# Two heads at once on half the rows: the 16-head attention of a transformer megakernel, and its layer norms

## What was changed

In attention 2 each pair of heads shares a tile of 128 rows without padding; the even head's matmuls use rows 0 to 63 of the array, the odd head's rows 64 to 127, each pair into two PSUM banks. Values become the stationary operand (64 columns, two column tiles), probabilities move, so the output comes out already turned; the sums come from a matmul with ones, and DVE inverts a 128x512 tile of sums per half (eight heads). The turning matmuls and ACT's copies of them go. All six projections of a sequence go through one bank. x's two norms become one by algebra (slope and eps). In all layer norms POOL's power is cut into eight instructions of four columns; and in four of the stages the statistics are taken at the end of the stage before, right after x is updated.

```diff
+def take_stats(core, b):
+    return core.nc.vector.bn_stats(core.ln_stat[:, ds(b * 6, 6)], core.x[:, ds(b * P, P)]).then_inc(core.ln_sems[0], 1)
+def layernorm(core, src, start, dst_t, t_scale=None, t_bias=None, taken=False, twice=False, buffers=None):
...
+    def dve_stats(v):
         for s, value in start:
             v.wait_ge(s, value)
+        if taken:
+            return
         with v.Fori(0, G) as g:
...
+    def dve_normalise(v):
         with v.Fori(0, G) as g:
+            v.wait_ge(rstd_done.sem, rstd_done.at(g, 1))
             for b in range(GB):
...
+                v.wait_ge(turned.sem, turned.at(g, b // 2 - 1))
+                nc.vector.tensor_scalar(xn[:, b * P:(b + 1) * P], src[:, ds((g * GB + b) * P, P)],
+                                        mean[:, ds(g * GB + b, 1)], rstd[:, ds(g * GB + b, 1)],
+                                        ALU.subtract, ALU.mult).then_inc(xn_done.sem, 1)
...
     def pool(p):
         p.wait_ge(var_done, n + 1)
-        nc.gpsimd.tensor_tensor(rstd, moments[:, 3 * B:4 * B], core.neg_half, ALU.pow).then_inc(rstd_done, 1)
...
+        for g in range(G):
+            cols = slice(g * GB, (g + 1) * GB)
+            nc.gpsimd.tensor_tensor(rstd[:, cols], var[:, cols], core.neg_half[:, cols], ALU.pow) \
+                .then_inc(rstd_done.sem, 1)
...
+        def stats(g, b):
+            v.wait_ge(xd.sem, xd.at(g, b + 1))
+            take_stats(core, g * GB + b)
...
             if b:
                 update(g, b - 1)
+                stats(g, b - 1)
...
                 nc.vector.tensor_tensor(xs, xs, bank[2 + half][:, 0:2 * P], ALU.add).then_inc(xd.sem, 1)
+                v.wait_ge(xd.sem, xd.at(g, half + 1))
+                for b in (2 * half, 2 * half + 1):
+                    take_stats(core, g * GB + b)
...
-    kT2 = arena.take(2 * TILES * GT).rearrange("p (s n) -> p s n", s=2)
+    kT = arena.take(TILES * GT)
     cT = arena.take(GT)
-    vaug = arena.take(GB * H * E1).rearrange("p (b h e) -> p b h e", b=GB, h=H)
+    v_rows = arena.take(GB * H * DH)
+    ones = arena.take(DH)
...
-    pT = [arena.take(GT) for _ in range(2)]
-    rsum = arena.take(2 * 4)
-    ao, aoT = [arena.take(H * DH) for _ in range(2)], arena.take(H * DH)
-    turned = (bank[6], bank[1])
+    pT = [[arena.take(GT) for _ in range(2)] for _ in range(2)]
+    rsum = arena.take(GT)
+    aoT = arena.take(H * DH)
+    nat_bank, turned_bank = (bank[0], bank[6]), (bank[2], bank[3])
+    Q0, K0, Q1, K1, V0, V1 = range(6)
...
+    ln_x, x_done = layernorm(core, x, start, dst_t=xnT, t_scale=lnp[:, 2:3], t_bias=lnp[:, 3:4], taken=True, twice=True)
     ln_ctx, ctx_done = layernorm(core, nat_buf, [(ctx_in, 16), (w_in, 48)] + start, dst_t=cnT,
-                                 t_scale=lnp[:, 0:1], t_bias=lnp[:, 1:2])
-    ln_x, x_done = layernorm(core, x, [ctx_done], dst_natural=nat_buf)
-    ln_xx, xx_done = layernorm(core, nat_buf, [x_done], dst_t=xnT, t_scale=lnp[:, 2:3], t_bias=lnp[:, 3:4])
+                                 t_scale=lnp[:, 0:1], t_bias=lnp[:, 1:2],
+                                 buffers=(qT[:, 0:6 * B], qT[:, 6 * B:10 * B], qT[:, 10 * B:11 * B]))
...
-        nc.gpsimd.memset(kT2.rearrange("p s n -> p (s n)"), 0.0).then_inc(set_, 1)
-        for f in (ln_ctx, ln_x, ln_xx):
+        for f in (ln_x, ln_ctx):
...
     def dve(v):
-        for f in (ln_ctx, ln_x, ln_xx):
-            f["dve"](v)
-        v.wait_ge(set_, 4)
+        ln_x["dve_stats"](v)
+        ln_x["dve_moments"](v)
+        ln_ctx["dve_stats"](v)
+        ln_ctx["dve_moments"](v)
+        ln_x["dve_normalise"](v)
+        ln_ctx["dve_normalise"](v)
...
+        def row_max(g, b, half):
+            n = nm[:, b % 2 * H:b % 2 * H + H].rearrange("p (t s) -> p t s", s=2)
+            v.wait_ge(nat.sem, nat.at(g, 4 * b + 2 * half + 2))
+            for part in range(2):
+                nc.vector.tensor_reduce(n[:, half * 4:half * 4 + 4, part],
+                                        nat_bank[part].rearrange("p (t k) -> p t k", t=4),
+                                        X, ALU.max, negate=True).then_inc(mx.sem, 1)
...
+        def normalise(g, b, half, c):
+            v.wait_ge(av.sem, av.at(g, 4 * b + 2 * half + 2))
+            c.link(nc.vector.reciprocal(rsum, bank[5]))
+            v.wait_ge(yd.sem, yd.at(g, b))
+            nc.vector.tensor_tensor(aoT[:, half * GT:(half + 1) * GT], bank[4], rsum, ALU.mult).then_inc(aon.sem, 1)
...
         def step(g, b, c):
-            for q in range(QUADS):
-                if more(g, b + 2) and q < 2:
-                    scale_q(g, b + 2, q)
-                if more(g, b + 1):
-                    row_max(g, b + 1, q)
-                if more(g, b + 1) and q == 3:
-                    split_max(g, b + 1, c)
-                if q:
-                    normalise(g, b, q - 1, c)
+            if more(g, b + 1):
+                row_max(g, b + 1, 0)
+                scale_q(g, b + 1, 1)
+            if b:
+                normalise(g, b - 1, 1, c)
+            if more(g, b + 1):
+                row_max(g, b + 1, 1)
+                split_max(g, b + 1, c)
             if b:
                 update(g, b - 1)
-            normalise(g, b, QUADS - 1, c)
+            if more(g, b + 2):
+                scale_q(g, b + 2, 0)
+            normalise(g, b, 0, c)
...
+        def natural(g, b, half):
+            t.wait_ge(qd.sem, qd.at(g, 2 * b + 1 + half))
+            t.wait_ge(kvc.sem, kvc.at(g, 4 * b + 1 + half))
+            t.wait_ge(mx.sem, mx.at(g, 4 * b + 2 * half))
+            for i in range(4):
+                at = columns(half * 4 + i, b)
+                for part in range(2):
+                    ins = nc.tensor.matmul(nat_bank[part][:, i * P:(i + 1) * P], qT[rows(part), at], kT[rows(part), at],
+                                           start=True, stop=True)
+                    if i == 3:
+                        ins.then_inc(nat.sem, 1)
...
+        def turned_scores(g, b, half):
+            t.wait_ge(nmc.sem, nmc.at(g, b + 1))
+            t.wait_ge(ex.sem, ex.at(g, 4 * b + 2 * half))
+            for i in range(4):
+                at = columns(half * 4 + i, b)
+                for part in range(2):
+                    nc.tensor.matmul(turned_bank[part][:, i * P:(i + 1) * P], kT[rows(part), at], qT[rows(part), at],
+                                     start=True, stop=False)
+                for part in range(2):
+                    h = 2 * (half * 4 + i) + part
+                    ins = nc.tensor.matmul(turned_bank[part][:, i * P:(i + 1) * P],
+                                           core.sel_head[rows(part), h * P:(h + 1) * P], nmT[b % 2][rows(part), :],
+                                           start=False, stop=True)
+                    if i == 3:
+                        ins.then_inc(st.sem, 1)
...
-            elif k < 4:
-                t.wait_ge(qd.sem, qd.at(g, 2 * b + k - 1))
+            if k == Q0:
+                t.wait_ge(kvc.sem, kvc.at(g, 4 * b))
+            elif k == K0:
+                t.wait_ge(qd.sem, qd.at(g, 2 * b + 1))
+            elif k == Q1:
+                t.wait_ge(kvc.sem, kvc.at(g, 4 * b + 1))
+            elif k == K1:
+                t.wait_ge(qd.sem, qd.at(g, 2 * b + 2))
...
-                src, wt = (xnT, wq) if k < 2 else (cnT, wk)
+                t.wait_ge(kvc.sem, kvc.at(g, 4 * b + 3))
+            if k in (V0, V1):
+                t.wait_ge(ct.sem, ct.at(g, b + 1))
+                ins = nc.tensor.matmul(bank[1], cT[:, b % GB * P:(b % GB + 1) * P],
+                                       wv[:, (k == V1) * GT:((k == V1) + 1) * GT], start=True, stop=True)
+            else:
...
+        def weigh(g, b, half):
+            t.wait_ge(ex.sem, ex.at(g, 4 * b + 2 * half + 2))
+            t.wait_ge(kvc.sem, kvc.at(g, 4 * b + 4))
+            t.wait_ge(aon.sem, aon.at(g, 2 * b + half))
+            for i in range(4):
+                for part in range(2):
+                    at = b % GB * H * DH + (2 * (half * 4 + i) + part) * DH
+                    nc.tensor.matmul(bank[4][rows(part), i * P:(i + 1) * P], v_rows[:, at:at + DH],
+                                     pT[half][part][:, i * P:(i + 1) * P], start=True, stop=True)
+            for part in range(2):
+                nc.tensor.matmul(bank[5][rows(part), :], ones, pT[half][part], start=True, stop=True).then_inc(av.sem, 1)
...
         def step(g, b):
...
+            turned_scores(g, b, 0)
+            if more(g, b + 1):
+                natural(g, b + 1, 0)
+                project(g, b + 1, Q1)
+            if b:
+                weigh(g, b - 1, 1)
+            if more(g, b + 1):
+                project(g, b + 1, K1)
+            turned_scores(g, b, 1)
+            if more(g, b + 1):
+                natural(g, b + 1, 1)
+                project(g, b + 1, V0)
+            if b:
+                project_out(g, b - 1, 0)
+            if more(g, b + 1):
+                project(g, b + 1, V1)
+            if b:
+                project_out(g, b - 1, 1)
```

(184 more changed lines are left out.)

129 lines of the change are left out of this document (46 added, 83 removed).

## The computation

```python
DIM = 128
HEADS = 16
DIM_HEAD = 64
INNER = HEADS * DIM_HEAD            # 1024
EPS = 1e-05
mu = jnp.mean(x, axis=-1, keepdims=True)
var = jnp.mean(jnp.square(x - mu), axis=-1, keepdims=True)
return (x - mu) * jax.lax.rsqrt(var + EPS) * w + b
```

## Baseline

| what | value |
|---|---|
| time, median of 3 runs | 3254.7 us (3253.61 to 3267.28) |
| time of the profiled execution | 3260.13 us |
| its span | 3258.3 us |
| PE / DVE / ACT / POOL busy | 70% / 49% / 36% / 29% |
| mean granted clock of TensorE | 0.832 |
| attention 0, its loop | about 56 to 342 us |
| attention 2, its layer norms | about 1265 to 1355 us |
| attention 2, its main loop | 1376 to 2045 us, 32 sequences |
| each of the three layer norm passes of attention 2: start of its POOL instruction | 1277.71, 1307.64, 1335.70 us |

### One profiled run, no edit

The page is one execution under the profiler, slowest core; times in us unless marked ns, Lnnn a source line. Parts: engine busy times, 40 slices in busy tenths (PEclk is TensorE's granted clock), DMA queues, the critical chain, the costliest instruction groups (busy, mean ns, idle before and its releaser), DMA issues.

```text
span 3258.3 us, 75665 instructions
## 1 busy us (share of the span) xinstructions
PE 2278.9 (70%) x24776; PEld 1912.2 (59%) x24777; DVE 1586.0 (49%) x4604; ACT 1186.7 (36%) x2283; POOL 959.4 (29%) x1100
## 2 busy tenths in 40 slices
PE   3999478888872892499999999569432316777770
PEld 2666367887872471288888888446222213766660
DVE  3656557776775235543434343433456562222225
ACT  2333157776762341233333333122212212434430
POOL 1111200000006263100000000323157774677771
PEclk9999678998985996699999999589555557998985
DMA  1000000000012122000000000320211133333326
GB/s 75 1 0 1 22 12 15 15 15 13 15 42 96 42 80 62 1 1 0 0 0 0 0 0 1 131 52 22 100 36 47 48 85 89 104 97 96 99 68 232
DMA packets 123041, 147.71 MB, mean 45 GB/s; under 512 B 27199, under 2 KB 103547, under 8 KB 121147
## 3 DMA queue, kind: packets, MB, share of 16 engines
q1 hardware_dynamic: 97779, 98.63, 10.4%
q0 software_dynamic: 25088, 46.59, 4.3%
HBM read 90.24 MB, written 59.36 MB: 46 GB/s over the span
## 4 chain that ended last, share of the span: by engine, by line
PE 46%; issue 16%; DVE 15%; POOL 10%; ACT 5%; DMA 4%; SPq 2%; DVEq 1%; POOLq 0%; ACTq 0%
POOL m_sorted_x L1992 5%; PE psum L1393 5%; POOL m_y L2015 4%; PE psum L1346 4%; PE psum L1321 3%; PE psum L1379 3%; PE psum L818 3%; PE psum L836 3%; PE psum L2139 2%; PE psum L2145 2%; PE psum L1370 2%; PE psum L2165 2%; ACT scratch L925 2%; PE psum L1350 2%; DMA m_y<-xnT,scratch 1%
## 5 line engine op out<-in xcount | busy, mean ns | idle before, releaser
L1992 POOL DMA_INDIRECT m_sorted_x<-scratch x352 | 343.2, 975 | 127.9 <-issue 101.4
L925 ACT ACTIVATE scratch<-psum 128x1024 bf16<-128x1024 f32 x320 | 322.9, 1049 | 25.6 <-PE psum L818 24.6
L2461 DVE COPY scratch<-psum 88x512 f32<-88x512 f32 (+2 forms) x156 | 107.3, 688 | 421.9 <-PE psum L2152 415.5
L2015 POOL DMA_INDIRECT m_y<-xnT,scratch x224 | 220.2, 983 | 229.3 <-ACT xnT L2257 163.4
L818 PE MATMUL psum<-scratch 128*128 128x128 bf16 x2560 | 212.8, 230 | 66.6 <-ACT scratch L925 50.4
L2145 PE MATMUL psum<-scratch,xnT 128*128 x784 | 190.2, 388 | 93.4 <-issue 62.3
L836 PE MATMUL psum<-scratch 128*128 128x32 bf16 x7680 | 245.8, 178 | 0.1
L836 PEld LDWEIGHTS psum<-scratch 128*128 128x128 bf16 x7680 | 231.6, 97 | 0.2 <-ACT scratch L925 0.2
L2015 POOL DMA_INDIRECT m_y<-scratch x200 | 196.6, 983 | 96.4 <-issue 56.5
L250 PE MATMUL psum<-consts,ln_xn 128*128 128x128 f32 x192 | 61.1, 458 | 221.8 <-DVE ln_xn L223 206.8
L818 PEld LDWEIGHTS psum<-scratch 128*128 128x128 bf16 x2560 | 165.9, 103 | 84.8 <-ACT scratch L925 56.1
(11 more groups left out here) (344 smaller groups left out, 5351.3 us busy)
## 6 DMA issues: line engine op xcount, KB each, us to landing
scratch<-m_sorted_x SPq DMA_DIRECT2D x432, 65.0 KB, 1.8
scratch<-m_y SPq DMA_DIRECT2D x16, 1024.0 KB, 5.8
scratch<-in_m_up SPq DMA_DIRECT2D x1, 5808.0 KB
m_sorted_x<-scratch POOLq DMA_INDIRECT x352, 2.3
m_sorted_x<-in_m_pad SPq DMA_DIRECT2D x83, 65.0 KB, 2.5
scratch<-scratch SPq DMA_DIRECT2D x32, 168.0 KB, 2.5
scratch<-in_ctx SPq DMA_DIRECT2D x2, 2048.0 KB, 11.2
scratch<-m_y SPq DMA_DIRECT2D x16, 256.0 KB, 3.0
```

The lines of the kernel that those rows point to most:

```text
L925: nc.scalar.activation(oh[n % 4], places_at[n % 2], ACT.Relu).then_inc(rla.sem, 1)
L1992: nc.gpsimd.indirect_dma_start(out=sorted_x, out_offset=bass.IndirectOffsetOnAxis(ap=index[i][:, n:n + 1], axis=0), in_=staged[i][:, n * R ...
L2015: nc.gpsimd.indirect_dma_start(out=y_rows, out_offset=bass.IndirectOffsetOnAxis(ap=y_index[q][:, i:i + 1], axis=0), in_=ys[q % RING][:, i ...
L2461: nc.vector.tensor_copy(hTs[u % 2][0:rows], bank[6 + u % 2][0:rows, :]).then_inc(hc.sem, 1)
```

## A guess before measuring

TensorE was taken to bound attention 2's loop: 2.9 us less a sequence, 93 us over 32, plus 82 us net from layer norms and statistics, gave 3255 - 93 - 82 = 3080 us, range 3030 to 3125.

## Timing with the edit

The edit saved 5.1% of the run time.

| | before | after |
|---|---|---|
| time, median | 3254.7 us | 3090.1 us (3084.21 to 3094.51, 8 runs) |
| ratio to before | | 0.9489 (95% interval 0.9475 to 0.9503) |
| span of the profiled execution | 3258.3 us | 3090.2 us |
| TensorE's mean granted clock | 0.832 | 0.823 |

The account below looks back on a forecast made before the run.

Parts of the forecast that it names:

- TensorE sets the pace: Attention 2's loop: TensorE bounds it, busy 576.67 of 587.96 us over 28 sequences, so work taken off it shortens the time.
- The strongest fear: Attention 2's loop: TensorE, two long reciprocals and the single bank run in series, 24 us a sequence, 3269 us; slower 0.02.
- turned scores: Attention 2's loop: turned scores with their maxima take 2.6 us less per sequence.
- natural scores: Attention 2's loop: natural scores take 1.5 us less per sequence.
- turning: Attention 2's loop: turning takes 0.9 us less per sequence.
- Value matmuls with the ones: Attention 2's loop: 16 value matmuls at 0.11 plus two pairs with the ones at 0.9 cost 0.2 us more per sequence.
- Changes of tile shape: Attention 2's loop: some eight changes per sequence, estimated at 0.15 us each, add 1.2 us.
- Waiting on the single bank: Attention 2's loop: 0.7 us more waiting per sequence on the single projection bank.
- The reciprocal's price: Attention 2's loop, DVE: 128 columns take 0.96 us, so 512 should take about 3.4 us, twice a sequence.
- The norms: Layer norms and statistics in all stages: 82 us less net, 50 of it gross from attention 2's norms (about 90 to 40).
- The cut of POOL's power instruction: Layer norms of attention 0, 1, 3 and the Fourier part: each saves 4.5 of the 5.4 us POOL instruction.
- the moved statistics: Statistics taken at the ends of the stages before: they come back in part there, 10 to 14 us in all.

## Looking back

### Why the prediction was right, and where its terms were off

**The main cause.** 3080 us were predicted and 3090.1 measured, from 3254.7. The largest part, 102.5 of 168 us between the traces, comes from the main loop of attention 2, and within it from the score matmuls of an even and an odd head running at the same time on two halves of TensorE's rows. A head's turned score with its maximum took 0.33 us before; after, two heads take 0.33 us together. With the same matmuls merely issued four even heads first and then four odd ones, the kernel took 3168.9 us, 79 us more, and inside one group of rows a head took 0.33 us again: half-height operands save nothing by themselves, only the alternation does. It alternates the PSUM bank too, and no run parts the two; but in the kernel before, full-height neighbours in different banks started no sooner than in the same one (0.06 us after a head's maximum in both cases), so different banks alone are not the cause. The Trainium skill, "TensorE: Matmul & The Clock Gate", Part 3, "Packing small matmuls", says that small matmuls addressed to different tiles run "concurrently in the same array". The trace agrees, with 0.13 us for each natural score in alternation (eight in 1.04).

**TensorE sets the pace: right.** It was taken as the bound of that loop before and after. It is busy 16.77 of 16.95 us of a sequence after the change, and what was added to its work by issuing even and odd heads in groups came out in the time. With the 3.36 us reciprocals replaced by copies DVE lost 5.1 us a sequence and the kernel only 24 us (3065.8): 0.25 us a sequence, and some 15 us in the loop's last step. The strongest fear, a chain of TensorE, two long reciprocals and one projection bank at 24 us a sequence, did not come about, though the chain of waits does run through the reciprocal.

**The terms of the loop's sum.** Savings a sequence, predicted and measured from start to start in the timelines: turned scores 2.6 and 2.55 us (5.31 to 2.76); natural scores 1.5 and 1.37 (3.45 to 2.08); turning 0.9 and 0.87. Their prices had been read from attention 0, whose row tiles have 32 rows and column tiles 32 columns: 0.13 and 0.11 us a matmul. That they would hold for tiles of 64 was assumed, and measured are 0.13 and 0.115. The additions were too large but for one. Value matmuls with the ones: 0.2 and 0.36 (3.40 to 3.76). Changes of tile shape: 1.2 (eight at 0.15, a price for which no row was given) against about 0.7, if the whole excess of the six projections, 6.18 us instead of 5.46, is put down to them; no run isolates that. Waiting on the single bank: 0.7 more was expected, but the time in which TensorE was not busy fell from 0.40 to 0.20 us (11.29 us over 28 sequences before, 5.61 after). That step failed: it added a wait without taking off those that the old loop had. So a sequence costs 4.0 us less and not 2.9.

**What was left out of the sum: the loop's ends.** Times 32 the 4.0 us would be 128 us, yet the loop with its ends gained 102.5. The 31 steps from the first turned scores to the last gained 119.6 us (644.5 to 524.9). The start lost 3.8 (24.8 to 28.6): with one bank nearly every projection waits for the one before to be copied out (0.69 to 1.55 us each), and TensorE ran longer at 1.2 GHz (granted clock 0.50 up to 1320, where the old start was at 1.00 some 6 us after it began). The last step lost 13.3 (18.5 to 31.8): little is left to fill the reciprocals, and the granted clock is 0.77 and then 0.73 where TensorE waits, as these two lines of its timeline show, the last value matmuls and the last projection (they last 1.09 and 2.05 us at full clock):

```profile
1863.48 1.88 PE L1385 MATMUL psum<-scratch 128*64 128x128 f32 x16 [4.30 <-DVE scratch L1276]
...
1871.24 3.79 PE L1395 MATMUL psum<-scratch 128*128 128x128 f32 x16 [4.18 <-DVE scratch L1276]
```

With copies in place of the reciprocals that last step took 16.4 us. The prediction multiplied the steady saving by 32 and said nothing of the ends. This omission cost the sum 17 us, and the additions that were too large more than made up for it.

**The reciprocal's price: right.** 3.4 us were scaled up from 0.96 us for 128 columns; 512 columns take 3.358 us. Four times 0.96 would be 3.84; 3.4 comes out only with a fixed part in each instruction, which the prediction did not state and the kernel before shows (0.18 us for 4 columns). DVE has 13.7 us a sequence where 15 were expected.

**The norms: 82 us expected, about 61 found.** Attention 2's own norms went from 88.5 to 41.0 us, near the 50 predicted. The cut of POOL's power instruction gave what was said: the first four columns are ready after 1.0 us instead of 5.4, and attention 0's start is 3.9 us shorter. The step that failed is that the moved statistics would cost 10 to 14 us in all. The two traces give 28: 2.0 us in attention 0's loop, 6.4 in the Fourier part's, and 10.7 and 9.3 in the two mixings, where TensorE has nothing to do (0.00 us busy) and DVE's updates are on the path. The last two are clear. The first two contain the clock: in five traces with the same code attention 0's loop took 272.6 to 280.7 us, against 274.1 in the kernel before, so no cost is shown there; and the Fourier part took 41.6 us in three of them and 43.7 and 43.9 in the others, where TensorE's clock rose later. In the mixings the move is worth nothing: with all statistics back at the stages' starts they were 10.4 and 9.6 us shorter and the norms behind them 8.9 us longer each. That run took 3103.6 us; its ratio to the kernel before is 0.9521 (0.9494 to 0.9549) against 0.9489 (0.9475 to 0.9503), so the whole move brings about 10 us, not 40.

**The errors mostly cancel, and that is luck.** The loop was 9 us better than predicted and the norms 21 us worse, and 4.9 us came from experts m1, where nothing was expected. With the norms alone, and the old loop, the kernel took 3200.4 us beside 3261.5 for the kernel before on that chip, 61 us less.

**Experts m1.** No line of it changed, and before its mixing it ran 4.9 us shorter. What differs is TensorE's clock: in the kernel before it fell to 1.2 GHz (granted 0.50) twice within the stage, for 3.4 us each, and it did so too with the new norms and the old loop; the two stages lasted 279.6 and 279.9 us to the first update of the mixing. In all five traces with the new loop it did not fall, and the stage took 274.7 to 276.0 us. TensorE had been busy 7.7 of the 10.4 us before the second fall, and 7.6 of 10.4 at the same place after the change, where the clock stayed up; the reason stays open.

### What to carry to other kernels

Matmuls that fill half of the rows gain only if neighbours in the instruction stream use different halves: alternate them. The kernel here also writes the two results to different banks; what one bank would do was not measured. Move small work to the tail of the stage before only where that tail leaves the engine idle; in the two mixings, where it did not, 10 us of statistics cost 10.7 and 9.3 us. And price a pipelined loop with its first and last step: a long instruction that is hidden in the steady state (here 3.36 us, twice) is largely exposed when the pipeline drains. Before a few us are ascribed to a change, look at the granted clock of the stretch: the same code ran up to 8 us apart in attention 0.

### What the runs showed of the hardware that was not expected

- A DVE tensor_scalar of 0.18 us took 6.05 us while POOL zeroed 8192 columns (6.93 us), with the new norms and the old loop. The tensor_tensor just before it, during the same memset, took its usual 0.21, and statistics on DVE beside that memset in the kernel before were hardly slower (four in 1.04 us instead of 1.02). The Trainium skill, "SBUF — State Buffer", "Who interferes with whom", says that a tensor_scalar in a two-port mode and a GpSimd instruction exclude each other for the whole instruction. The trace fits this, with the 6.05 us beside the 0.18; in which mode the instruction ran it does not show.
- POOL's power of 128x32 takes 5.43 us and of 128x4 takes 1.00: eight pieces are 8 us of POOL, longer in sum but ready sooner.
- Half-height float32 score matmuls, not alternated, cost as much as full-height ones: 0.33 us with the bfloat16 one behind them, in both.
- At a seam between two groups of rows the two neighbours overlap even when the rest does not, so grouping the score matmuls cost 2.2 us a sequence and not the 3 to 4 that were estimated for a complete loss.
- In attention 0's loop the granted clock fell to 0.50 for a few us at a time in every trace, at other places in each, though TensorE was busy 247 of 279 us there before. The same code took 272.6 to 280.7 us.
